# A decoder block on one core: transfers of 100 rows in the mixing stage issued as 96 rows and 4

### What does this kernel compute?

```python
scores = (einsum('bhqd,bhkd->bhqk', q, k) + einsum('bhqd,qkd->bhqk', q, rel_pos)) / sqrt(HEAD_DIM)
attn = softmax(scores)
local_ctx = einsum('bhqk,bhkd->bhqd', attn, v)
...
combined = gate * local_ctx + (1.0 - gate) * global_attn
x = x + (combined.transpose(0, 2, 1, 3).reshape(b, s, D_MODEL) @ Wo.T + bo)
...
# context: h = einsum('eth,efh->etf', layernorm(x), ctx); out = einsum('etf,efh->eth', gelu(h), ctx)
x = x + out
...
# experts: gates = top2_softmax(cos_scores + route_scores); out = sum over e of gate * (gelu(x w1 + b1) w2 + b2)
```

### What was edited?

Every transfer of 100 rows in the mixing stage (rel, v, x, and the store of x2), also those of the first sequence that the stage before issues, is issued as two, of rows 0 to 95 and 96 to 99. The context's tail of 82 rows is issued as 80 and 2. The counts in the waits follow. Bytes, buffers and order stay the same. The transfers of q, k, mem, ct and the 640 rows of cn are not touched.

```diff
+PIECES = (slice(0, 96), slice(96, 100))
...
+def move(sp, dst, src, done):
+
+    for part in PIECES:
+        sp.dma_start(dst[part], src[part]).then_inc(done, DMA)
...
                     for n in range(HP):
                         heads = row(rel_d[n].rearrange("(o b) f -> b o f", b=B), b)
-                        sp.dma_start(rel[:, n * HG:(n + 1) * HG, :],
-                                     heads.rearrange("o (q k) -> q o k", q=T)).then_inc(ld_rel, DMA)
+                        move(sp, rel[:, n * HG:(n + 1) * HG, :], heads.rearrange("o (q k) -> q o k", q=T), ld_rel)
 
                 def load_v(b):
                     if after(b, 1):
                         sp.wait_ge(pv_ok, b)
-                    sp.dma_start(vt[:], row(v_d, b)).then_inc(ld_v, DMA)
+                    move(sp, vt, row(v_d, b), ld_v)
...
-                    sp.dma_start(xin[:], row(x, b)).then_inc(ld_x, DMA)
+                    move(sp, xin, row(x, b), ld_x)
...
-                    sp.dma_start(cn[par][0:CR, CF, :], c[CF * P:C]).then_inc(ld_cn[par], DMA)
+                    for part in (slice(0, 80), slice(80, CR)):
+                        sp.dma_start(cn[par][part, CF, :], c[CF * P:C][part]).then_inc(ld_cn[par], DMA)
...
-                    sp.dma_start(row(x2_d, b), x2[:]).then_inc(st_x2, DMA)
+                    move(sp, row(x2_d, b), x2, st_x2)
...
-                        dve.wait_ge(ld_rel, HG * DMA * (b + 1))
+                        dve.wait_ge(ld_rel, 2 * HG * DMA * (b + 1))
...
-                    pe.wait_ge(ld_v, DMA * (b + 1))
+                    pe.wait_ge(ld_v, 2 * DMA * (b + 1))
...
-                        pe.wait_ge(ld_cn[par], turn(b, par) * 2)
+                        pe.wait_ge(ld_cn[par], turn(b, par) * 3)
```

More of the change, by code:

```diff
@@ L515, in load_rel @@
             heads = rel_d[n].rearrange("(o b) f -> b o f", b=B)[0]
-            sp.dma_start(self.rel[:, n * HG:(n + 1) * HG, :],
-                         heads.rearrange("o (q k) -> q o k", q=T)).then_inc(self.ld_rel, DMA)
+            move(sp, self.rel[:, n * HG:(n + 1) * HG, :], heads.rearrange("o (q k) -> q o k", q=T), self.ld_rel)
     def scores(self, pe, qt, kt, bank):
@@ L528, in add @@
     def add(self, dve, bank):
-        dve.wait_ge(self.ld_rel, HG * DMA)
+        dve.wait_ge(self.ld_rel, 2 * HG * DMA)
         for n in range(HG):
@@ L1098, in _ @@
                         sp.dma_start(first["memt"].rearrange("p g t -> p (g t)"), mem_d[0]).then_inc(sem("p3_ld_mem"), DMA)
-                        sp.dma_start(first["xin"], x[0]).then_inc(sem("p3_ld_x"), DMA)
+                        move(sp, first["xin"], x[0], sem("p3_ld_x"))
                         sp.wait_ge(st_v[0], DMA)
-                        sp.dma_start(first["vt"], v_d[0]).then_inc(sem("p3_ld_v"), DMA)
+                        move(sp, first["vt"], v_d[0], sem("p3_ld_v"))
                     if t == 17:
@@ L1372, in step @@
                         if move is load_x and left(i, 4):
-                            sp.wait_ge(st_x2, DMA * GB)
+                            sp.wait_ge(st_x2, 2 * DMA * GB)
                             norm.load(sp, g0)
@@ L1400, in step @@
                     if there(b):
-                        pool.wait_ge(ld_x, DMA * (b + 1))
+                        pool.wait_ge(ld_x, 2 * DMA * (b + 1))
                         nc.gpsimd.tensor_tensor(xin[:], xin[:], bo_row[:], ALU.add).then_inc(xb_ok, 1)
@@ L1532, in step @@
                         if after(b, 1):
-                            dve.wait_ge(st_x2, DMA * b)
+                            dve.wait_ge(st_x2, 2 * DMA * b)
                         nc.vector.tensor_tensor(x2[:], p_x2[0:T, :], xres[:], ALU.add).then_inc(x2_ok, 1)
@@ L1833, in _ @@
                     weights.load(sp, n)
-                sp.wait_ge(sem("p3_st_x2"), DMA * B)
+                sp.wait_ge(sem("p3_st_x2"), 2 * DMA * B)
                 sp.wait_ge(router.ct_ok, 1)
@@ L1889, in _ @@
                 gelu(g, 0, 0)
-                act.wait_ge(sem("p3_st_x2"), DMA * B)
+                act.wait_ge(sem("p3_st_x2"), 2 * DMA * B)
                 gelu(g, 0, 1)
```

### What does the profiler show before the change?

One profiled execution on the slowest core, in us unless ns is written; L12 is line 12 of the kernel. 1 busy time (PEld: TensorE's weight loads), 2 busy tenths in 40 slices (PEclk: granted clock), 3 DMA queues, 4 the chain that ended last, 5 costly groups with the idle time before them and its releaser, 6 DMA issues. The chain is left out here.

```text
span 1599.5 us, 27130 instructions
## 1 busy us (share of the span) xinstructions
PE 1499.5 (94%) x9291; PEld 1111.2 (69%) x9291; DVE 811.1 (51%) x1507; ACT 766.9 (48%) x2048; POOL 224.4 (14%) x306
## 2 busy tenths in 40 slices
PE   4999999995998999999999989899999999999998
PEld 4888887874555555555555545788888788888887
DVE  5767655554444444444444445565455454544444
ACT  3646563333776666666666663442322322223232
POOL 1000000002332222222223323310000000000000
PEclk9999998997999999999999999999999999999999
DMA  5444527986787888877777886412020100201010
GB/s 151 159 150 141 186 103 257 365 287 192 240 253 247 261 261 257 259 254 247 247 247 247 257 286 191 141 49 73 1 80 1 61 20 1 80 0 67 0 41 14
DMA packets 170328, 254.79 MB, mean 159 GB/s; under 512 B 60482, under 2 KB 89282, under 8 KB 170254
## 3 DMA queue, kind: packets, MB, share of 16 engines
q1 hardware_dynamic: 170254, 253.80, 49.1%
HBM read 187.41 MB, written 66.36 MB: 159 GB/s over the span
## 5 line engine op out<-in xcount | busy, mean ns | idle before, releaser
L1862 ACT ACTIVATE p_h_hi<-p_ph,p_b_col 128x512 fp32r<-128x512 f32 (+2 forms) x112 | 72.1, 643 | 295.7 <-PE p_ph L61 295.6
L1435 ACT ACTIVATE p_rel_sc<-p_rel_sc,p_nmax 100x100 f32<-100x100 f32 x496 | 179.9, 365 | 40.5 <-DVE p_nmax L1516 40.5
L1925 DVE SCALAR_TENSOR_TENSOR arena<-p_po,p_gts,arena 128x512 f32<-128x512 f32 x180 | 134.9, 750 | 112.9 <-PE p_po L61 112.3
L1684 PE MATMUL p_px<-p_cn,p_gt 128*100 128x512 f32 (+1 forms) x384 | 182.3, 612 | 0.1
L59 PE MATMUL p_ph<-p_xnt_hi,p_w_lo 128*128 128x512 f32 (+2 forms) x448 | 168.6, 376 | 7.2 <-PEq L1319 4.2
L1660 PE MATMUL p_pup<-p_ct,p_xnt 128*100 128x360 f32 (+1 forms) x512 | 164.3, 473 | 9.2 <-ACT p_xnt L1463 7.2
L60 PE MATMUL p_ph<-p_xnt_lo,p_w_hi 128*128 128x512 f32 (+2 forms) x448 | 165.8, 370 | 0.0
L61 PE MATMUL p_ph<-p_xnt_hi,p_w_hi 128*128 128x512 f32 (+2 forms) x448 | 165.7, 370 | 0.0
L59 PE MATMUL p_po<-p_w_hi,p_h_lo 128*128 128x512 f32 x400 | 156.8, 392 | 2.1 <-DVE p_h_lo L1899 2.1
L60 PE MATMUL p_po<-p_w_lo,p_h_hi 128*128 128x512 f32 x400 | 155.8, 390 | 0.0
L61 PE MATMUL p_po<-p_w_hi,p_h_hi 128*128 128x512 f32 x400 | 155.8, 390 | 0.0
(11 more groups left out here) (237 smaller groups left out, 2927.6 us busy)
## 6 DMA issues: line engine op xcount, KB each, us to landing
p_ct<-in_ctx_t SPq DMA_DIRECT2D x32, 1444.0 KB, 7.7
p_cn<-in_ctx_n SPq DMA_DIRECT2D x32, 1280.0 KB
rel_scratch<-p_rs SPq DMA_DIRECT2D x10, 2000.0 KB, 8.4
p_rel_sc<-rel_scratch SPq DMA_DIRECT2D x128, 156.2 KB
p_w_raw<-in_w SPq DMA_DIRECT2D x32, 256.0 KB, 2.9
p_xt<-in_x SPq DMA_DIRECT2D x8, 800.0 KB
xn_scratch<-p_xn SPq DMA_DIRECT2D x8, 800.0 KB
q_scratch<-p_q SPq DMA_DIRECT2D x8, 800.0 KB, 3.6
```

The costliest lines, as they stand in the source:

```text
L1435: last = nc.scalar.activation(sc[:, h, :], sc[:, h, :], ACT.Exp, bias=nmax[:, h:h + 1], scale=SCALE, accum_out=sums[:, h:h + 1])
L1684: last = nc.tensor.matmul(p_x2[0:T, :], gt[0:r, c, :], cn[par][0:r, c, :], start=c == 0, stop=c == CC - 1)
L1862: nc.scalar.activation(h_hi[:, slot(e, j), 0:n], p_h[j][:, 0:n], ACT.Gelu, bias=bias)
L1925: nc.vector.scalar_tensor_tensor(out=dst, in0=p_o[u % 3][:], scalar=gts[g.par][:, t, e:e + 1], in1=acc[:, t, :], op0=ALU.mult, op1=ALU.add ...
```

### How fast was the old version?

| | |
|---|---|
| time, median of 3 runs | 1605.47 us (1600.43 to 1611.65) |
| the profiled execution | 1601.29 us, span 1599.5 us |
| TensorE busy | 1499.5 us, 94% of the span |
| VectorE, ScalarE, GpSimd busy | 51%, 48%, 14% |
| steady steps of the mixing stage | from about 380 to 980 us of the span |
| time of one step, from one start of GpSimd's addition to x (610.38 us) to the next (629.34 us) | about 19.0 us |
| GpSimd waiting for loads of x, whole span | 404.6 us in 31 waits |

### What happened to the run time?

The kernel now needs 2.9% less time.

| | before | after |
|---|---|---|
| median | 1604.73 us | 1558.76 us (1553.14 to 1563.07) |
| ratio, 95% interval | | 0.9708 [0.9661, 0.9754] |
| profiled execution's time, span | 1601.29 us, 1599.5 us | 1559.31 us, 1557.5 us |

The change saves 46 us. The forecast was 1576 us, range 1556 to 1600.

A forecast was written before the change was run, and what follows sets the result against it. It took the mixing stage's issuing queue, held back by unevenly loaded DMA engines, as having no slack. Saving 1.0 of 1.2 us a step over about 30 steps, 1605.5 - 30 gave 1576 us, range 1556 to 1600.

The forecast's parts named there:

- the issuing queue was held back by an uneven load: Mixing stage: queue without slack, rel loads 2.47 us and x 3.72 us against v's 0.30, some DMA engines full, others idle.
- the transfers of 100 rows were the uneven ones: Mixing stage: by the Trainium skill 100 rows go to 10 DMA engines, 96 to 16; no row showed single engines.
- x lands several us earlier and TensorE's waits go: Mixing stage: x, 14.4 us from issue to use, comes earlier; TensorE's waits of 20.6 and 5.0 us are 1.2 us a step.
- 1.0 us a step over about 30 steps: Mixing stage: 1.0 of the 1.2 us a step of TensorE's waits counted as saved, 30 us in all.
- The 19.0 us: Mixing stage: assumed length of a step before the change, making the 400 us from 480 to 880 us 21 steps.
- The forecast's pace of about 17.9 us a step: Mixing stage after the change: TensorE, 92.14% busy, sets the pace at about 17.9 us.
- The sum: Mixing stage: TensorE's waits, 20.6 us for probability products plus 5.0 us for v loads, over 21 steps: 1.2 us a step.
- The forecast's case of nearly all idle time gone: Mixing stage: removing nearly all of TensorE's idle 7.86 us in 100 over 600 us would give 1560 us.
- the extra issues would fit: Issuing queue, mixing stage: 8 more issues a step at 0.30 us, 2.4 us, fit once the held-back 9.88 and 3.72 us shrink.
- The rival: Issuing queue: a rel load's 2.4 us is descriptor work; 1.0 us a step more, 1636 us; slower by over 1%: chance 0.10.

### Why was the prediction right, and where its sizes were off?

**Main cause.** In the mixing stage the DMA engines, not TensorE, set the pace: the context's last 82 rows of each sequence lay on few DMA engines, and these held back the queue that issues everything. Between 480 and 880 us the kernel before had 35 half-microsecond stretches in which the DMA share was 0.10 to 0.16 of 16 engines, about two engines; with these rows spread it had 2. Issuing these 82 rows as 80 and 2, with nothing else changed, took the kernel from 1604.0 to 1557.28 us, as much as the whole change (1558.76 us). The same 82 rows in two pieces of 41 took 1701.69 us. In that kernel 97 of 800 stretches had a share of at most 0.09, about one engine. So it is the row count of a piece and not the number of pieces that matters, and the busy engines follow it.

**The forecast said that the issuing queue was held back by an uneven load: right.** The queue needed 9.88 us for four loads of relative scores and 3.72 us for one of x before; with only the tail split, the same five issues took 1.94 and 0.29 us. The mean DMA share rose from 0.82 to 0.89, and to 0.94 with all splits. The evidence at hand was a mean share of 0.82 together with a load of v that took 0.30 us to issue where one of x took 3.72 us and one of relative scores 2.47 us, and that reading held. The forecast gave all three the same bytes; that is so for x and v, 200 KB each, while a load of relative scores has 156 KB, which makes the sign stronger and not weaker.

**It said that the transfers of 100 rows were the uneven ones: true, but the lesser part.** Split alone they took the kernel to 1574.57 us, 29 us; as 50 and 50 rows they gave 1605.72 us, nothing. On top of the split tail they add nothing that can be seen (1558.76 against 1557.28 us, and the ranges of the runs overlap), because by then the queue waits for buffers to come free and not for the DMA engines. The forecast mentioned the tail only as one more issue, though it was the largest single part of the unevenness. The diff had the number needed to rank it, 82. The Trainium skill (DMA: Bandwidth & Descriptors, "Why a DMA increments its semaphore by 16 and not by 1") takes the largest divisor up to 16, which is 2 for 82 and 10 for 100. As an estimate by that rule, the 164 KB of 82 rows put 164 / 2 = 82 KB on the fullest engine, and as 80 and 2 rows 160 / 16 + 4 / 2 = 12, 70 KB less. The 1225 KB of 100 rows put 1225 / 10 = 122.5 KB there, and as 96 and 4 rows 1176 / 16 + 49 / 4 = 86, 37 KB less. The measured order agrees: 164 KB in the tail were worth 47 us, 1225 KB in the others 29 us.

**It said that x lands several us earlier and TensorE's waits go: right.** From the start of the issue of x to GpSimd's addition 14.4 us became 6.4 us. TensorE's waits for the probability products, 20.6 us in 400, and for v, 5.0 us, are gone; a new one of 10.5 us for the normalized input of the context products took a part back. Splitting x itself is not needed for a gain: with only the loads of relative scores split, and x whole, the kernel took 1586.35 us, 18 us less.

**It counted 1.0 us a step over about 30 steps, 30 us: too small, this is the term that was mis-sized.** The measured steps are 19.24 us before and 17.75 us after, 1.49 us over 31 steps, 46 us. The 19.0 us was read from two neighbouring starts, and the mean over 31 intervals is longer. The forecast's pace of about 17.9 us a step didn't come from TensorE's busy share either: 92.14% of 19.0 us is 17.5 us, and 17.75 us was measured. The sum counted only TensorE's waits, as if its busy time were fixed. From 480 to 880 us TensorE was busy for 371.36 us before and 388.28 us after, so a step had 0.928 x 19.24 = 17.86 us busy and 1.38 idle, and has 0.971 x 17.75 = 17.23 busy and 0.52 idle. 0.86 us came from idle time, less than the 1.0 us that the forecast counted, and 0.63 us from time that counted as busy, which it put at nothing. The forecast's case of nearly all idle time gone gave 1560 us, and the measured 1558.76 us lies beside it by luck: 0.52 us of idle time a step is still there, and the shorter busy time made up for it. The two stretches:

```profile
480.00:880.00 400.00, 371.36 (x2714) 218.65 (x2706) 184.27 (x355) 269.18 (x944) 108.67 (x146) 0.99 0.81 253
```

```profile
480.00:880.00 400.00, 388.28 (x2932) 233.55 (x2931) 209.83 (x387) 287.72 (x1028) 117.91 (x155) 1.00 0.92 272
```

(The kernel before, then after; PE busy is the second number, the granted clock the third from the end.) The clock's rise from 0.99 to 1.00 would be, as an estimate, some 0.2 us of the 0.63. Most of the 0.63 shows as slightly shorter matmuls (the down products of 128 rows 617 ns before, 600 after; the score products 269 and 257). These two follow the granted clock: with only the loads of relative scores split, a kernel that the DMA engines still pace, the clock was 1.00 and they took 600 and 257 ns; with the tail as 41 and 41 it was 0.88 and they took 752 and 364. How the 0.63 us divides between the clock and the rest is not settled.

**It said that the extra issues would fit: right.** The eight issues of relative scores took 3.65 us, and the queue then waited 86.3 us in 400 for x's buffer. The rival, that a load of relative scores takes 2.4 us to issue by its own descriptor work, falls with the run that split only the context's last rows: these loads stayed whole there, and their issue shrank from 2.47 to 1.94 / 4 = 0.49 us.

### What carries over to other kernels?

A queue on which issues of like transfers take 0.3 us at one place and 2 to 4 us at another, and which never waits for a semaphore, is held by the DMA engines; if their mean share is well below 1 at the same time (0.82 here), look for transfers whose row count shares out badly, and rank them by what a split takes off the fullest engine (70 KB for the 82 rows here, 37 KB for all transfers of 100 rows, by the estimate above), not by their bytes. Short stretches with a share near 1/16 or 2/16 show the few engines that everything waits for. Cut such a transfer into a piece of a multiple of 16 rows and a small rest: 82 rows as 80 and 2 were worth 46.7 us, as 41 and 41 they cost 97 us. Once the queue waits for buffers (86.3 us in 400 for x's buffer here), further splits of this kind bring nothing (1558.76 against 1557.28 us). A busy share of TensorE near 97% is no such sign: with only the transfers of 100 rows split it was 97.1% too, and 16 us were still to be had.

### What did the runs show of the hardware that was not expected?

A single transfer of 164 KB, 3.5% of the bytes of a step, held back all the others on the queue: with it spread, four loads that were otherwise unchanged issued in 1.94 us and not 9.88 us. The mean DMA share went the other way from the load that mattered: 0.66 in the slowest kernel, 0.82 before and 0.89 to 0.94 in the fastest, so a low share was the sign of a DMA limit and not of room. In short stretches about one or two of the 16 engines worked alone, at 20 to 22 GB/s each, while GpSimd waited for x. Pieces as small as 2 and 4 rows cost no time that can be seen, with 8 more issues a step.
